# A mixture-of-experts tail that joins its rows in planes and adds them into the output by accumulating transfers

**Profile.** The page is one execution under the profiler, slowest core; times in us unless marked ns, Lnnn a source line. Parts: engine busy times, 40 slices in busy tenths (PEclk is TensorE's granted clock), DMA queues, the critical chain, the costliest instruction groups (busy, mean ns, idle before and its releaser), DMA issues. The chain is left out here.

```text
span 889.9 us, 18385 instructions
## 1 busy us (share of the span) xinstructions
PE 811.0 (91%) x6266; PEld 653.9 (73%) x6266; DVE 550.6 (62%) x1660; ACT 409.8 (46%) x1159; POOL 387.9 (44%) x468
## 2 busy tenths in 40 slices
PE   4899999999999999999999999978699997987991
PEld 3677776887767797776788667758588886876881
DVE  2777777666687666678676678776277443433341
ACT  1357767516777623776651465641143222222220
POOL 1046666304666412665530352550245843443532
PEclk9999999999999999999999999989699999998896
DMA  8603333115333303333211000073668835688334
GB/s 194 203 25 120 133 106 119 60 63 172 120 132 104 109 3 129 101 120 131 85 48 52 1 2 1 13 273 142 228 182 262 267 49 106 159 252 283 60 43 119
DMA packets 66768, 106.09 MB, mean 119 GB/s; under 512 B 7462, under 2 KB 30216, under 8 KB 66632
## 3 DMA queue, kind: packets, MB, share of 16 engines
q1 hardware_dynamic: 58344, 92.22, 31.0%
q0 software_dynamic: 8336, 12.70, 8.1%
HBM read 67.78 MB, written 41.05 MB: 122 GB/s over the span
## 5 line engine op out<-in xcount | busy, mean ns | idle before, releaser
L597 POOL TENSOR_TENSOR prob<-prob,tail 128x549 f32<-128x549 f32 (+4 forms) x288 | 188.6, 689 | 172.1 <-DVE tail L1223 172.1
L1003 ACT ACTIVATE prob<-prob,tail 128x549 f32<-128x549 f32 (+4 forms) x320 | 168.7, 531 | 108.2 <-DVE tail L1217 108.2
L1217 DVE CUSTOM_DVE_ANT_0 prob<-work,mask 128x552 f32<-128x552 f32 (+4 forms) x320 | 134.4, 457 | 30.6 <-PE work L784 29.0
L844 PE MATMUL y_text<-shared,v_mem 128*64 128x512 f32 (+4 forms) x640 | 100.9, 428 | 1.2 <-DVE shared L1248 0.9
L605 POOL TENSOR_TENSOR xg<-xg,es_hi 128x512 fp32r<-128x512 f32 x48 | 61.2, 1296 | 81.6 <-ACT es_hi L1034 81.6
L721 PE MATMUL work<-xhi,ring 128*128 128x276 f32 x256 | 78.5, 307 | 8.2 <-DVE tail L1217 6.7
L984 ACT ACTIVATE qk_hi<-work 128x552 fp32r<-128x552 f32 x64 | 40.4, 632 | 83.8 <-PE work L723 83.8
L815 PE MATMUL turned<-ident,prob 128*128 128x128 f32 x448 | 72.0, 291 | 5.0 <-POOL prob L597 5.0
L722 PE MATMUL work<-xlo,ring 128*128 128x276 f32 x256 | 75.3, 294 | 0.0
L723 PE MATMUL work<-xhi,ring 128*128 128x276 f32 x256 | 75.2, 294 | 0.0
L1686 PE MATMUL work<-ring,fxhi 128*128 x168 | 72.1, 429 | 0.0
(11 more groups left out here) (304 smaller groups left out, 2029.5 us busy)
## 6 DMA issues: line engine op xcount, KB each, us to landing
ring<-wsplit SPq DMA_DIRECT2D x24, 1536.0 KB, 10.0
wsplit<-es_hi SPq DMA_DIRECT2D x48, 256.0 KB, 2.3
wsplit<-xg SPq DMA_DIRECT2D x48, 256.0 KB, 3.2
xg<-_L_ffn_kernel_gating_EDF SPq DMA_DIRECT2D x16, 256.0 KB, 2.9
xg<-in_L_ffn_kernel_up_EDF SPq DMA_DIRECT2D x16, 256.0 KB, 2.8
xg<-in_L_ffn_kernel_down_EFD SPq DMA_DIRECT2D x16, 256.0 KB, 2.9
out<-ysum SPq DMA_DIRECT2D x1, 2196.0 KB, 9.4
acc<-in_txt SPq DMA_DIRECT2D x4, 512.0 KB, 8.9
```

Source lines behind the costliest of these rows:

```text
L597: nc.gpsimd.tensor_tensor(rows, rows, share[0:SIZE[i], p % 2, i, h:h + 1].to_broadcast([SIZE[i], SEEN[i]]), ALU.mult).then_inc(norm_done, 1)
L844: mm = nc.tensor.matmul(y_text[64 * h:64 * h + 64, lo - T0:512], v[0:KSIZE[j], j, cols], probT(h, j, lo - KSTART[j], T - KSTART[j]), start ...
L1003: nc.scalar.activation(rows, rows, ACT.Exp, scale=-1.0, bias=low[0:SIZE[i], p % 2, i, h:h + 1], accum_out=total[0:SIZE[i], p % 2, i, h:h + ...
L1217: nc.vector.tensor_tensor_reduce(dst, src, m, 1.0, 3.0e38, ALU.add, ALU.min, low[rows, p % 2, i, h:h + 1]).then_inc(unit_free, 1)
```

**Timings so far.**

- median of three runs: 889.8 us
- the profiled execution: its time, its span: 891.66 us, 889.9 us
- TensorE busy: 811.0 us (91%)
- GpSimd busy: 387.9 us (44%)
- chain that ended last: `DMA ysum<-yb,row`, `DMA ysum<-ysum`: 10%, 1% of the span
- GpSimd's scatters of tiles 18 to 41: 24, idle 72.8 us before them, 57.8 of it until `DMA ysum<-yb,row`
- `out<-ysum`, the copy at the end: 2196.0 KB, 9.4 us
- `ysum<-mask`, the zeros: 1536.0 + 112.0 KB

**Task.**

```python
h = tokens(x, W, b, cls_token, pos_emb)             # 4 images of 37 tokens
h = concatenate([h, txt], axis=1)                   # (4, 549, 256), f32
h = h + attention(layernorm(h), w_q, w_k, w_v, w_o) # 16 heads of 64, causal
x2 = layernorm(h)
probs = softmax(x2 @ router)                        # 8 experts
weights, indices = top_k(probs, 2); weights = softmax(weights)
# every token goes to its two experts (F = 512), f32
y = sum over the two: weight * (silu(x2 @ gate[e]) * (x2 @ up[e])) @ down[e]
out = h + y                                         # 2196 rows of 256
```

**Change tried.** There are three planes in DRAM (`planes`), all zeros at first; the zeros are written in eight transfers of 896 rows during the attention. h goes straight to `out`. Tiles 0 to 31 write their rows, without accumulation and without waiting for each other, to plane 0 or 1 by whether the pair is its token's first or second; unused rows of tiles 18 to 31 go to dummy rows behind the planes. Tiles 32 to 41 accumulate into plane 2, each waiting for the one before. Three accumulating transfers of a whole plane each (2196 rows) add the planes to `out`: after the scatter of tile 33, after that of tile 37, and after the last. The copy at the end is gone. VectorE works out the new row numbers at tile 13.

```diff
-MERGED = -(-(B - 1) * T // 16) * 16
+LATE = 32
+WIDE = 1952
+ZERO_ROWS = 7 * 128
-        ysum = nc.dram_tensor("ysum", (2 * ROWS, C), F32)
+        planes = nc.dram_tensor("planes", (3 * ROWS + (LATE - PRE) * SLOT, C), F32)
...
-                                                   (ysum, first[:, b, :], acc[:, b * (NT - 1):(b + 1) * (NT - 1), :], h_out)):
+                                                   (out[b], first[:, b, :], acc[:, b * (NT - 1):(b + 1) * (NT - 1), :], h_out)):
...
-                        if n == BATCH_PIECES + 2:
+                        if BATCH_PIECES < n < 2 * BATCH_PIECES and n % 2 == 1:
                             sp.wait_ge(mask_made, 2)
...
+                            at = (n - BATCH_PIECES) // 2 * ZERO_ROWS
+                            sp.dma_start(planes[at:at + ZERO_ROWS, :].rearrange("(i p) c -> p i c", p=128),
+                                         mask[:, 0:C].unsqueeze(1).to_broadcast([128, ZERO_ROWS // 128, C])).then_inc(plane_out, 16)
...
-                    sp.wait_ge(added[(NTILE - 1) % NY], 16 * ((NTILE - 1) // NY + 1))
-                    sp.dma_start(out.rearrange("b t c -> (b t c)").rearrange("(a n) -> a n", a=144),
-                                 ysum[SPARE:ROWS, :].rearrange("r c -> (r c)").rearrange("(a n) -> a n", a=144)
-                                 ).then_inc(copied, 16)
-                    sp.wait_ge(copied, 16)
+                    sp.wait_ge(h_out, 32 * B)
+                    sp.wait_ge(merged, 48)
...
                     def scatter(t):
 
                         pool.wait_ge(y_made, t + 1)
-                        if t < PRE:
-                            at = row_two[:, t:t + 1]
+                        if t == PRE:
+                            pool.wait_ge(two_made, 1)
+                        to = bass.IndirectOffsetOnAxis(ap=row_two[:, t:t + 1].bitcast(U32), axis=0)
+                        if t < LATE:
+                            nc.gpsimd.indirect_dma_start(out=planes[:, :], out_offset=to, in_=yb[:, t % NY, :],
+                                                         in_offset=None).then_inc(added[t % NY], 16)
                         else:
-                            at = row[:, t:t + 1]
-                            if t > PRE:
+                            if t > LATE:
                                 pool.wait_ge(added[(t - 1) % NY], 16 * ((t - 1) // NY + 1))
-                        nc.gpsimd.indirect_dma_start(
-                            out=ysum[:, :], out_offset=bass.IndirectOffsetOnAxis(ap=at.bitcast(U32), axis=0),
-                            in_=yb[:, t % NY, :], in_offset=None, compute_op=ALU.add).then_inc(added[t % NY], 16)
+                            nc.gpsimd.indirect_dma_start(out=planes[:, :], out_offset=to, in_=yb[:, t % NY, :],
+                                                         in_offset=None, compute_op=ALU.add).then_inc(added[t % NY], 16)
 
-                    def merge():
+                    def merge(n):
 
-                        for k in range(NY):
-                            pool.wait_ge(added[k], 16 * len(range(k, PRE, NY)))
                         pool.wait_ge(h_out, 32 * B)
-                        flat = ysum[:, :].rearrange("r c -> (r c)")
-                        one_, two_ = (flat[C * at:C * (at + MERGED)].rearrange("(a n) -> a n", n=2048) for at in (SPARE, ROWS + SPARE))
-                        nc.gpsimd.dma_start(one_, two_, accum_op=ALU.add, max_dma_last_dim=8192).then_inc(merged, 16)
+                        if n < 2:
+                            for k in range(NY):
+                                pool.wait_ge(added[k], 16 * len(range(k, LATE, NY)))
+                        else:
+                            pool.wait_ge(added[(NTILE - 1) % NY], 16 * ((NTILE - 1) // NY + 1))
+                        if n:
+                            pool.wait_ge(merged, 16 * n)
+                        at = n * ROWS + SPARE
+                        nc.gpsimd.dma_start(out.rearrange("b t c -> (b t c)").rearrange("(a n) -> a n", n=WIDE),
+                                            planes[at:at + NTOK, :].rearrange("r c -> (r c)").rearrange("(a n) -> a n", n=WIDE),
+                                            accum_op=ALU.add, max_dma_last_dim=8192).then_inc(merged, 16)
 
                     for t in range(NTILE):
-                        if t == PRE:
-                            pool.wait_ge(merged, 16)
                         scatter(t)
-                        if t == PRE - 1:
-                            merge()
+                        if t == LATE + 1:
+                            merge(0)
+                        if t == LATE + 5:
+                            merge(1)
                         if t + NG < NTILE:
...
+                    merge(2)
```

More of the change, by code:

```diff
@@ L233, in fusion_block_kernel @@
         share2 = keep("share2", [128, NTILE])
-        row_two = keep("row_two", [128, PRE], I32)
+        row_two = keep("row_two", [128, NTILE], I32)
         expert_i = keep("expert_i", [1, NTILE], I32)
@@ L258, in fusion_block_kernel @@
         second = room(PRE)
+        dummy_at = room(LATE - PRE)
         wsplit = nc.dram_tensor("wsplit", (2, E, NPIECE, 128, 512), F32)
         x2rows = nc.dram_tensor("x2rows", (ROWS, C), F32)
-        ysum = nc.dram_tensor("ysum", (2 * ROWS, C), F32)
+        planes = nc.dram_tensor("planes", (3 * ROWS + (LATE - PRE) * SLOT, C), F32)
         consts, valid_made, ids_made = sem("consts"), sem("valid_made"), sem("ids_made")
@@ L274, in fusion_block_kernel @@
         zero_made, zero_out, x2_out, h_out = (sem(n) for n in ("zero_made", "zero_out", "x2_out", "h_out"))
-        NCONST = 7
+        NCONST = 8
         NHEAD = 4
@@ L523, in store_batch @@
                         at = SPARE + b * T
-                        for dst, a, rest, done in ((x2rows, xhat[0:T0, 0, :], xhat[:, 1:NT, :], x2_out),
-                                                   (ysum, first[:, b, :], acc[:, b * (NT - 1):(b + 1) * (NT - 1), :], h_out)):
-                            sp.dma_start(dst[at:at + T0, :], a).then_inc(done, 16)
-                            sp.dma_start(dst[at + T0:at + T, :].rearrange("(i p) c -> p i c", p=128), rest).then_inc(done, 16)
+                        for dst, a, rest, done in ((x2rows[at:at + T, :], xhat[0:T0, 0, :], xhat[:, 1:NT, :], x2_out),
+                                                   (out[b], first[:, b, :], acc[:, b * (NT - 1):(b + 1) * (NT - 1), :], h_out)):
+                            sp.dma_start(dst[0:T0, :], a).then_inc(done, 16)
+                            sp.dma_start(dst[T0:T, :].rearrange("(i p) c -> p i c", p=128), rest).then_inc(done, 16)
                         if not final:
@@ L532, in _ @@
                     sp.wait_ge(zero_made, 1)
-                    for dst in (x2rows, ysum):
-                        sp.dma_start(dst[0:SPARE, :], es_hi[:, 0, 0:C].bitcast(F32)).then_inc(zero_out, 16)
-                    sp.wait_ge(zero_out, 32)
+                    sp.dma_start(x2rows[0:SPARE, :], es_hi[:, 0, 0:C].bitcast(F32)).then_inc(zero_out, 16)
+                    sp.wait_ge(zero_out, 16)
                     sp.wait_ge(patch_ready, 2)
                     for n in range(PIECES):
-                        if n == BATCH_PIECES + 2:
+                        if BATCH_PIECES < n < 2 * BATCH_PIECES and n % 2 == 1:
                             sp.wait_ge(mask_made, 2)
[L540 to L544, removed]
+                            at = (n - BATCH_PIECES) // 2 * ZERO_ROWS
+                            sp.dma_start(planes[at:at + ZERO_ROWS, :].rearrange("(i p) c -> p i c", p=128),
+                                         mask[:, 0:C].unsqueeze(1).to_broadcast([128, ZERO_ROWS // 128, C])).then_inc(plane_out, 16)
                         load_piece(n)
@@ L632, in make_tables @@
                                        allow_small_or_imprecise_dtypes=True).then_inc(consts, 1)
+                        nc.gpsimd.iota(dummy_at, pattern=[[SLOT, LATE - PRE]], base=3 * ROWS, channel_multiplier=1,
+                                       allow_small_or_imprecise_dtypes=True).then_inc(consts, 1)
                         nc.gpsimd.iota(ahead, pattern=[[-1, E]], base=E, channel_multiplier=0,
@@ L669, in body @@
                             pool.wait_ge(row_made, 1)
-                            pool.wait_ge(plane_out, 32)
+                            pool.wait_ge(plane_out, 16 * NPAIR)
                             for t in range(NHEAD):
@@ L1030, in split_upper @@
                         if p == 0:
-                            act.wait_ge(zero_out, 32)
+                            act.wait_ge(zero_out, 16)
                         for k in range(2):
@@ L1424, in pre_rows @@
                                                             op0=ALU.mult, op1=ALU.add))
-                        nc.vector.tensor_copy(row_two[:, :], map_a[:, 0, :]).then_inc(row_made, 1)
+                        nc.vector.tensor_copy(row_two[:, 0:PRE], map_a[:, 0, :]).then_inc(row_made, 1)
```

(22 more changed lines are left out.)

**Forecast.** It took GpSimd's first-in, first-out queue of waiting scatters and merges as the bound: tile 33 at 814.3, last scatter near 874, last merge 14 to 15 us, ending at 888 to 889; a little off gives 886 us, range 872 to 898.

**Effect.** Slower: a run takes 1.3% more time than it did.

The changed kernel takes 901.36 us (median; 896.13 to 904.81) against 888.48 us for the kernel before in the same runs: ratio 1.0134, 95% interval 1.0093 to 1.0175. A second set of runs on another occasion gave 899.07 against 889.27 us, ratio 1.0091 (1.0057 to 1.0125).

The account below looks back on a forecast made before the run.

Parts of the forecast that it names:

- the weighing of tile 33 at 814.3 us instead of 836.8: Tiles 18 to 31, freed of chain and old merge: at 4.86 us a tile, y of tile 33 comes at 814.3.
- GpSimd's queue works first in, first out: Scatters behind a merge wait for it: scatter 34 lands about 833, 38 at 861; if scatters passed merges, near 872 us.
- the last scatter's landing at 874 us: End of the chain: after the second merge until about 860, scatter 38 lands at 861 and 39 to 41 end near 874.
- 14 to 15 us from there to the end: Last merge, with nothing to hide behind: 14 to 15 us where the plain copy took 9.4, ending at 888 to 889.
- took 2.5 us off: At the end of the sum: a little off 888 to 889, as part of the measured merge is latency that does not grow.
- one way to end on the other side: Merges into the output slower per byte, say 20 us each, ending near 903 us; slower by over 1% got 0.20.
- About 22 us: Gain ahead of tile 33, from removing the merge at tile 17 and the chain from tiles 18 to 31.
- Gives most of this back: Behind tile 33: three whole-plane merges of 13 to 15 us by size, two in the scatter chain, one bare at the end.

**Why the prediction was wrong: the gain came short, and more than all of it was given back.**

The main cause of the measured slowdown: three accumulating transfers of a whole plane (the merges) stand where the end of the kernel waits for them. The two that run among the last ten scatters hold up a chain in which every scatter waits for the one before; with these two left out the kernel took 880.35 us, 0.9911 of the kernel before, against 899.07 with them. The third stands bare at the end, longer than the copy it replaces.

- The prediction said that tiles 18 to 31, freed of the chain and of the old merge, would bring the weighing of tile 33 at 814.3 us instead of 836.8. Right in kind: it came at 818.7. Counted from the weighing of tile 0 over two profiles of each kernel, tile 33 comes after 172.0 us instead of 187.6, a gain of about 16 and not 22.
- What it missed there is a new wait: TensorE, no longer held back, reaches an expert's weights before they have landed (8.97 us between two tiles instead of 4.87). The forecast puts tile 33 at 166.3 us after tile 0 (814.3 less the 648.0 of the kernel before); with only one sixth of the last four expert loads moved, the gap was gone and it came after 167.4. About 3 us of that reached the end of the kernel (244.9 us from tile 0 against 247.6 and 248.1). The rest of the miss is that the profile of the kernel before, from which the forecast was worked out, was the longer of two up to there (188.8 and 186.5 us).
- It said that GpSimd's queue works first in, first out, so that a scatter behind a merge lands only after it, and put the last scatter's landing at 874 us. The times came out: the scatter behind the first merge kept the next one waiting until 13.0 us after its own start, instead of 4.4, and from tile 33 to the last landing it had 59.7 us and measured 57.9 (818.7 to 873.0 + 3.6). That it is the queue's order that does it isn't shown: beside plain copies on SyncE's queue the scatters still stood 10.7 and 9.0 us apart. The Trainium skill, "DMA: Bandwidth & Descriptors", section "Two DMAs through the same engine are not ordered", says that within one queue of one DMA engine descriptors start in order but are pipelined. This trace agrees with the starting order, with the 13.0 us, but does not prove it.
- It said 14 to 15 us from there to the end. It was 17.8: the last merge was issued 0.6 us after the landing, took 13.5, no more than expected, but 3.7 us passed behind it, where the copy left 0.4. That term wasn't in the sum.
- It took 2.5 us off for the part of a merge that does not grow with size. Some of this was there: by size alone the old merge's 11.3 us for 1,648 KB make 15.1 us for 2,196 KB, and the last merge took 13.5, which is 1.0 us less than the 14.5 in the sum. The first two took 15.1 and 15.0. It also summed in span and gave that as a time; the execution's own time is 1.7 us more.
- These terms make the profiled run: 888.5 + 4.4 - 1.8 + 3.3 = 894.4 of span, 896.13 of time, inside the range of 872 to 898. The median is 5.2 us above that. A longer execution of the same kernel (902.31 us) had its extra 5.6 us ahead of tile 0, in the attention stage.
- It named one way to end on the other side: accumulating into the output at 20 us a merge, which ends near 903 us. The median of 901.36 lies near that by chance, as no merge of the profiled run took more than 15.1 us.

So two steps failed. "About 22 us" of gain counted no wait for expert weights and was about 16. "Gives most of this back" came to 21 us in the sum, less the 2.5 taken off, without the 3.7 us behind the last landing; by the traces it is about 22 us lost behind tile 33 (75.7 and 76.0 us against 53.1 and 54.0), so all of the gain and 6.7 us more. Of the 22, about 15 are the two early merges and about 7 the last one with what follows it (13.5 + 3.7 against 9.4 + 0.4).

What stays open: medians differ by 10 to 13 us, and only 6.7 of them lie behind tile 0. Six executions of kernels with the same program up to there had tile 0 at 645.3 to 654.0 us, two of the kernel before at 646.8 and 648.0. The zero writes are unlikely to be the cause. The batch of attention beside them took 143.1 us in the profiled run from one row store to the next, and 143.2 before. In the longer execution it took 145.6, but the two batches behind it, without zero writes, were longer as well (146.7 and 146.3 us against 144.0 and 144.1), and the mean granted clock of the three was 0.96, 0.95 and 0.93 of full speed against 0.99, 0.98 and 0.96; whether the clock made them longer isn't shown. And the kernel without the early merges, with the same zero writes, comes to tile 0 at an estimated 646.4 us (its median less its stretch from tile 0 and less the 1.7 us), as the kernel before does. Whether the change lengthens the attention or these runs fell long isn't settled. Nor is the share of the queue's order in the 15 us, against that of what all queues share: with the first two merges as plain copies on SyncE's queue, 9.9 of 15.5 us stayed, but a copy is also shorter (9.3 us).

**What to carry to other kernels.**

Before a bulk transfer is put beside a serial chain, price it by what it holds up, in its own queue or in another, and not by its own overlap: two merges of 15 us each cost the chain 15 us in all, and moved ahead of the chain they held the gathers instead (889.26 us against 880.35 without them). Taking a tile stage off one chain exposes the next supply (here an expert load), so part of the gain is to be written off. The last transfer needs its full time and what follows it in the sum.

**What the runs showed of the hardware that was not expected.**

- Another queue is no free lane: beside a plain copy of 2196 KB on SyncE's queue, the next scatter on GpSimd's queue, which waits for the one before to land, could be issued only 10.7 and 9.0 us after it, instead of 4.4. The Trainium skill, "DMA: Bandwidth & Descriptors", section "Queues, rings and completion order", says that each engine takes turns between its queues packet by packet; by that alone one would expect a small scatter to get through early, which these two did not.
- A kernel that ends with GpSimd's accumulating transfer ends 3.6 to 3.7 us after it has landed (six profiles); one that ends with SyncE's copy, 0.4 us after (two profiles). What fills that time wasn't tried.
- In the changed kernel a scatter without accumulation occupies GpSimd for 0.99 us (mean of 32), one with accumulation for 1.59 (median of 10).
